# The maxima's turn by TensorE placed behind four score matmuls of a chunk's last period

## What was changed

The turn of the next chunk's maxima, its copy by VectorE and the item number on which SyncE waits move from the beginning of period 7 to behind the first four of its sixteen score matmuls (two transposed ones and two for maxima). This holds for the 31 turns inside chunks; the turn ahead of the first chunk stays. The number of instructions is unchanged.

```diff
--- before.py
+++ after.py
@@ -89,6 +89,7 @@
     SCORES = STAGES * EXPS
     O_PERIOD = 2
     MEAN_PERIOD = 7
+    TURN_STEP = 4
     SQUARE_EXP = 6 * 2 * HG + 4
     with ExitStack() as ctx:
         rig = Rig(nc, ctx, "p2")
@@ -312,7 +313,7 @@
 
         def max_item(c):
 
-            pairs = (PERIODS - 1) * PER if left(c) >= 2 else REST
+            pairs = (PERIODS - 1) * PER + TURN_STEP // 2 if left(c) >= 2 else REST
             return first_item(c) + pairs + (c > 0)
 
         def den_item(c):
@@ -1050,10 +1051,10 @@
                     rest = left(c)
                     at = 0
                     for p in range(PERIODS):
-                        if p == PERIODS - 1 and rest >= 1:
-                            copy_rows(c + 1, item + at, (item + at) % MSLOTS)
-                            at += 1
                         for x in range(p * PER, (p + 1) * PER):
+                            if x == (PERIODS - 1) * PER + TURN_STEP // 2 and rest >= 1:
+                                copy_rows(c + 1, item + at, (item + at) % MSLOTS)
+                                at += 1
                             if x < REST and rest >= 1:
                                 reduce(item + at, (item + at) % MSLOTS, EARLY + x)
                                 at += 1
@@ -1291,11 +1292,11 @@
                     if c == CPB:
                         pe.wait_ge(k_ones[1], 16)
                     for p in range(PERIODS):
-                        if p == PERIODS - 1 and rest >= 1:
-                            transpose_max(c + 1, item + at, (item + at) % MSLOTS)
-                            at += 1
                         x, n_s = p * PER, p * 2 * HG
-                        for step in ORDER:
+                        for n, step in enumerate(ORDER):
+                            if p == PERIODS - 1 and n == TURN_STEP and rest >= 1:
+                                transpose_max(c + 1, item + at, (item + at) % MSLOTS)
+                                at += 1
                             if step == "exp":
                                 scores_T(c, n_s)
                                 n_s += 1
```

## The computation

```python
def _attention(x, Wq, Wk, Wv, Wo):
    B, L, D = x.shape
    q = (x @ Wq.T).reshape(B, L, H, dh)     # k, v likewise
    ...
    attn = jnp.einsum('blhd,bmhd->bhlm', q, k) / scale
    p = jax.nn.softmax(attn, axis=-1)
    o = jnp.einsum('bhlm,bmhd->blhd', p, v).reshape(B, L, D)
    return o @ Wo.T
...
x = x + _attention(_tc_rmsnorm(x, t, g1w, g1b, b1w, b1b), Wq, Wk, Wv, Wo)
return x + _swiglu(_tc_rmsnorm(x, t, g2w, g2b, b2w, b2b), gate_w, hid_w, out_w)
```

## Baseline

| what | value |
|---|---|
| median of three executions | 3051.42 us |
| the profiled execution: its time, its span | 3050.13 us, 3048.3 us |
| TensorE (PE) busy | 2996.8 us, 98% |
| VectorE (DVE) busy | 2047.2 us, 67% |
| ScalarE (ACT) busy | 1365.2 us, 45% |
| share of TensorE in the chain that ended last | 91% |
| granted clock of TensorE, mean | 0.995 |
| turns of the maxima (L1258) | 32, 276 ns each |
| issue of the rows' transfer in the stretch shown below | at 1046.17 us |
| eight reductions of the maxima (L959) in the same period | from 1046.26 us, 4.88 us together |

### Profiler output for the unedited kernel

The page is one execution under the profiler, slowest core; times in us unless marked ns, Lnnn a source line. Parts: engine busy times, 40 slices in busy tenths (PEclk is TensorE's granted clock), DMA queues, the critical chain, the costliest instruction groups (busy, mean ns, idle before and its releaser), DMA issues.

```text
span 3048.3 us, 39260 instructions
## 1 busy us (share of the span) xinstructions
PE 2996.8 (98%) x14960; PEld 2052.2 (67%) x14960; DVE 2047.2 (67%) x2872; ACT 1365.2 (45%) x2504; POOL 1647.2 (54%) x840
## 2 busy tenths in 40 slices
PE   7999999999999999999999999999999999999999
PEld 5778655555555555555555554778888878888887
DVE  4557889898998989899898984733333375333233
ACT  3221566666666666666666665311111142111111
POOL 4300589999999999999999997211111010211110
PEclk9999999999999999999999999999999999999999
DMA  6874578787887878888787688300000230100001
GB/s 225 296 248 174 124 167 184 166 184 165 177 175 171 184 166 182 166 177 176 170 184 166 142 189 202 128 21 21 21 21 21 83 142 31 42 21 21 21 0 55
DMA packets 129282, 396.98 MB, mean 130 GB/s; under 512 B 12368, under 2 KB 29648, under 8 KB 100832
## 3 DMA queue, kind: packets, MB, share of 16 engines
q0 software_dynamic: 30336, 213.92, 34.5%
q1 hardware_dynamic: 98784, 180.91, 18.7%
HBM read 126.06 MB, written 67.11 MB: 63 GB/s over the span
## 4 chain that ended last, share of the span: by engine, by line
PE 91%; ACT 4%; DVE 3%; issue 1%; DMA 0%; SPq 0%; ACTq 0%; DVEq 0%
PE p_bank L1438 22%; PE p2a_sT L1240 16%; PE p2a_o_ps L1269 16%; PE p2a_smax L1251 14%; PE p_bank L1456 11%; PE p_tile L1205 8%; ACT p2a_prob L787 3%; PE p2a_smax L1280 2%; PE p_bank L1401 2%; DVE p_a L1114 0%; PE p2a_smax L1359 0%; PE p_ss L1192 0%; DVE p_x_rms L1005 0%; DVE p_sq L879 0%; PE p_bank L1424 0%
## 5 line engine op out<-in xcount | busy, mean ns | idle before, releaser
L959 DVE TENSOR_REDUCE p_part<-p2a_smax 128x1 f32<-128x512 f32 x2048 | 1251.4, 682 | 85.6 <-PE p2a_smax L1251 74.4
L787 ACT ACTIVATE p2a_prob<-p2a_sT 128x512 f32<-128x512 f32 x2048 | 1035.9, 624 | 479.5 <-PE p2a_sT L1240 475.3
L390 POOL TENSOR_TENSOR p2a_pair_sum<-p2a_prob 128x1024 f32<-128x1024 f32 x384 | 964.8, 2516 | 117.1 <-ACT p2a_prob L787 116.4
L1240 PE MATMUL p2a_sT<-p2a_qbuf,p2a_kbuf 97*128 97x512 f32 x2048 | 843.5, 413 | 7.0 <-ACT p2a_prob L787 4.0
L1251 PE MATMUL p2a_smax<-p2a_kbuf,p2a_qbuf 96*128 96x512 f32 x2048 | 806.0, 396 | 1.7 <-DVE p_part L959 1.3
L1240 PEld LDWEIGHTS p2a_sT<-p2a_qbuf,p2a_kbuf 97*128 97x128 f32 x2048 | 388.8, 190 | 299.9 <-issue 188.6
L1269 PE MATMUL p2a_o_ps<-p2a_prob,p2a_vbuf 128*32 128x512 f32 x4096 | 496.2, 602 | 0.0
L1251 PEld LDWEIGHTS p2a_smax<-p2a_kbuf,p2a_qbuf 96*128 96x128 f32 x2048 | 390.6, 191 | 78.0 <-DVE p_part L959 3.1
L1111 DVE TENSOR_TENSOR p_act_sb<-p_bank,p_act_sb 128x512 f32<-128x512 f32 x128 | 88.5, 691 | 518.8 <-ACT p_act_sb L820 518.8
L390 POOL TENSOR_TENSOR p2a_total<-p2a_prob 128x1024 f32<-128x1024 f32 x128 | 313.3, 2457 | 191.6 <-ACT p2a_prob L787 191.6
L820 ACT ACTIVATE p_act_sb<-p_bank 128x512 f32<-128x512 f32 x128 | 76.5, 598 | 713.8 <-PE p_bank L1438 713.8
(11 more groups left out here) (100 smaller groups left out, 2750.5 us busy)
## 6 DMA issues: line engine op xcount, KB each, us to landing
p2a_total<-p2a_pair_sum POOLq DMA_DIRECT2D x192, 1024.0 KB, 8.3
qk_scr<-p_out_qk SPq DMA_DIRECT2D x128, 256.0 KB, 3.2
p2a_kbuf<-qk_scr SPq DMA_DIRECT2D x96, 256.0 KB, 11.8
p2a_qbuf<-qk_scr SPq DMA_DIRECT2D x96, 256.0 KB, 7.3
p_gu_raw<-in_w_blocks SPq DMA_DIRECT2D x12, 1024.0 KB, 5.1
p_xc<-in_xT SPq DMA_DIRECT2D x8, 1024.0 KB, 6.8
v_scr<-p_out_v SPq DMA_DIRECT2D x32, 256.0 KB, 2.3
p2a_vbuf<-v_scr SPq DMA_DIRECT2D x32, 256.0 KB, 17.6
```

What stands on the lines that cost most here:

```text
L390: pool.tensor_tensor(out, prob[:, at, heads, :], prob[:, at + 1, heads, :], ALU.add).then_inc(pair_added, 1)
L787: act.activation(prob[:, i % TILES, h, :], sT[:, s_bank(n), :], ACT.Exp, scale=SCALE).then_inc(exp_done, 1)
L959: dve.tensor_reduce(part[:, k // KC, k % KC:k % KC + 1], smax[:, slot, :], AX_X, ALU.max).then_inc(smax_free, 1)
L1240: pe.matmul(sT[:, s_bank(n), :], kbuf[c // CPB % 2][:, h, i * P:(i + 1) * P], qbuf[c % 4][:, h, :], start=True, stop=True).then_inc(sT_rea ...
```

## A guess before measuring

TensorE was taken to bound the kernel where the change acts, with 91% of the chain of waits. A rest of 0.01 to 0.03 us per chunk, 31 x 0.02 = 0.6 us, gave 3052.0 us, between 3048.5 and 3056.5.

## Timing with the edit

New time over old: 1.0585, so slower.

The changed kernel takes 3229.63 us (median of six executions, 3224.24 to 3235.39) against 3050.51 us for the kernel before, measured beside it. The ratio is 1.0585, with a 95% interval of 1.0573 to 1.0596: slower by 179 us.

What follows compares the result with a forecast made beforehand.

Steps and rivals of the forecast that it cites:

- The forecast of the landing: Rows issued at about 1047.75 land after 2.3 us, at 1050.1, ahead of the next chunk's first score at 1051.65.
- The strongest way to slower: Turn costs its full 0.28 us behind four score matmuls, delaying exponentials about 0.2 us per chunk: 6.2 us, 3057.6 us.
- the longest landing: The rows' slowest transfer, 3.9 us, would just reach the next chunk's first score at 1051.65.
- The cost of the turn: Almost free at the period's beginning, 0.1 us behind four score matmuls; 0.01 to 0.03 us remains per chunk.
- TensorE's wait for ScalarE: Last transposed score waits 0.53 us for the sixth exponential; TensorE delays under about 0.25 us end inside, unless exponentials slip.

## Looking back

### Why the prediction was wrong

**The main cause.** The change moves not only TensorE's turn but also the issue of the next chunk's row of maxima, 8 KB, from 0.5 us ahead of GpSimd's 1 MB transfer of a sum to 1.1 us behind one. The rows then land 7.3 us after their issue instead of 2.3, TensorE stands still for about 3.3 us at the beginning of 30 chunks, and behind 29 of these stops it works at 1.2 GHz for a while, about 6 us in most. The kernel before with nothing but this issue held back took 3229.06 us, against 3229.63 us for the change and 3050.51 us for the kernel before. The changed kernel with the sum issued behind the rows again took 3063.97 us. The timeline of the kernel before shows the two issues that stood so close:

```profile
1040.86 0.88 POOL L399 DMA_DIRECT2D p2a_total<-p2a_pair_sum  x1
...
1046.17 0.52 SPq L559 DMA_DIRECT2D p2a_qbuf<-p2a_rows  x1
...
1046.65 0.88 POOL L399 DMA_DIRECT2D p2a_total<-p2a_pair_sum  x1
```

**The forecast of the landing failed.** The prediction was 3052.0 us, between 3048.5 and 3056.5. Its step that failed reads: issue at about 1047.75, landing after 2.3 us, at 1050.1, ahead of the next chunk's first score at 1051.65. The issue moved as forecast, by 1.6 us from the period's beginning. The 2.3 us were taken over as if they belonged to the transfer, but they belonged to its moment. The megabyte issued at 1040.86 landed after 7.0 us, 1.7 us behind the issue of the rows, and these landed right behind it, after 1.9 us; the next megabyte was issued at 1046.65, behind the rows. These rows are in the trace of the kernel before and stand in no step of the prediction. At the new moment the landing took 7.3 us, and the first score came 3.4 us late.

**The strongest way to slower was the wrong one.** It priced a dearer turn at 6.2 us in all, with 3057.6 us. The prediction saw that the longest landing, 3.9 us, would just reach the first score, but put no price on a missed landing and the slow matmuls behind it. It gave slower by over 0.2% a chance of 0.09.

**The cost of the turn was small, but not hidden.** The forecast was almost nothing at the old place and about 0.1 us at the new, of which all but 0.01 to 0.03 us would vanish in TensorE's wait for ScalarE. The line of the turns, up to 900 and up to 1500 us, gives chunk lengths: (1481.4 - 851.7) / 13 = 48.44 us in the kernel before,

```profile
L1258 PE MATMUL p2a_smax<-p_ident,p_negmax x12: 271/276/276, 318.2 to 851.7; 128*16 128x128 f32 x12
...
L1258 PE MATMUL p2a_smax<-p_ident,p_negmax x25: 271/276/276, 318.2 to 1481.4; 128*16 128x128 f32 x25
```

(1481.2 - 851.7) / 13 = 48.42 us in the kernel before with the sum's transfer later,

```profile
L1260 PE MATMUL p2a_smax<-p_ident,p_negmax x12: 271/276/276, 319.4 to 851.7; 128*16 128x128 f32 x12
...
L1260 PE MATMUL p2a_smax<-p_ident,p_negmax x25: 271/276/276, 319.4 to 1481.2; 128*16 128x128 f32 x25
```

(1485.8 - 854.9) / 13 = 48.53 us in the changed kernel with the same sum later,

```profile
L1261 PE MATMUL p2a_smax<-p_ident,p_negmax x12: 271/275/275, 319.3 to 854.9; 128*16 128x128 f32 x12
...
L1261 PE MATMUL p2a_smax<-p_ident,p_negmax x25: 271/275/275, 319.3 to 1485.8; 128*16 128x128 f32 x25
```

and (1459.3 - 858.6) / 11 = 54.61 us in the changed kernel.

```profile
L1259 PE MATMUL p2a_smax<-p_ident,p_negmax x11: 271/275/275, 318.9 to 858.6; 128*16 128x128 f32 x11
...
L1259 PE MATMUL p2a_smax<-p_ident,p_negmax x22: 271/275/275, 318.9 to 1459.3; 128*16 128x128 f32 x22
```

The turn in its new place costs 0.09 us per chunk against the kernel before, and 0.11 against the kernel that shares the later sum, where 0.01 to 0.03 were forecast; over 31 chunks this is about 3 us instead of 0.6. The wait did not hide it: the wait for the sixth exponential is 0.48 us in the changed kernel where it was 0.53, and the eight exponentials of the period take 4.32 us where they took 4.23, so the delay passed on to ScalarE. These 3 us alone would have left the time inside the range.

**What the 6.17 us per chunk are made of.** These are the difference of 54.61 and 48.44 us, in the middle of the attention. The rows' lateness is 3.4 us. The half clock is 2.7 us: the first period of a chunk lasts 8.5 us instead of 5.8, and with the wait filled by 14 spare matmuls, which keeps the clock at 1.00, the kernel took 3153.68 us, 76 us less than the change. The turn is the rest, 0.09 us. Over all 30 chunks the traces give about 101 us for the lateness, 74 for the slow first periods and 3 for the turn, against 176 us between the two profiled executions.

**Where the rows stand while they wait.** What the 16 DMA engines moved in the changed kernel from 1023.69 (the issue of the rows) to 1028.60, and from there to 1029.10, by queue: packets, MB, share of the engines. The queue q0 is GpSimd's and q1 SyncE's; the megabyte goes in 128 packets of 8 KB and the rows in 16 of 512 bytes.

```profile
q0 software_dynamic: 112, 0.92, 98.6%
...
q0 software_dynamic: 16, 0.13, 262.2%
q1 hardware_dynamic: 16, 0.01, 8.5%
```

None of the rows' packets starts in the 4.9 us behind their issue, while 112 of the megabyte's 128 do; they start together with its last 16. In a chunk of the changed kernel with the sum issued behind the rows they all start between 1.1 and 1.4 us after their issue, so most of the delay comes before the rows' first byte moves.

**What stays open.** The runs show that the order of the two issues decides, and the trace shows that the rows' packets don't start before the megabyte's last 16, but not which part of the chip holds them back. The Trainium skill, "DMA: Bandwidth & Descriptors", section "Issuing engines are not separate DMA queues", has transfers of all issuing engines run on the same 16 DMA engines, and the 7.3 us agree with that. The Trainium skill's section "Queues, rings and completion order" has each engine drain a whole packet of descriptors from one queue before it switches to another. A wait behind 1 MB, whose own landing took 8.7 us, agrees with that in kind; how much of the megabyte makes such a packet no run here shows.

### What to carry to other kernels

A landing time read from a trace belongs to the moment of issue and to what other transfers are then under way. Before a small transfer on which the critical engine waits is moved, look at what the other queues issue in the microseconds around the old and the new moment, and keep it ahead of the large ones. A wait of TensorE like the one here must be priced with the slow matmuls behind it, in most chunks 2.7 us on top of 3.4, and where the wait can't be removed, spare matmuls in it can return that part, as they did here with 76 us.

### What the runs showed of the hardware that had not been expected

A transfer of 8 KB issued by SyncE 0.9 to 1.1 us behind a transfer of 1 MB issued by GpSimd landed after 7.3 to 7.4 us (median); issued 0.5 or 1.2 us ahead of it, it landed after 2.3 and 1.8 us. A stop of TensorE whose matmul gap the trace gives as 3.3 us and its weight load gap as 4.2 us was enough in most chunks for the granted clock to fall to 0.50 for 6 us, though the engine was at full clock and busy up to it; behind one such stop of 30 it stayed at 1.00. With 14 more matmuls in each of these gaps the kernel took 3153.68 us, without them 3229.63 us.
